# An audio tower: where SyncE issues the load of the next x and of the dense heads' ranks

**Profile.** The page is one execution under the profiler, slowest core; times in us unless marked ns, Lnnn a source line. Parts: engine busy times, 40 slices in busy tenths (PEclk is TensorE's granted clock), DMA queues, the critical chain, the costliest instruction groups (busy, mean ns, idle before and its releaser), DMA issues.

```text
span 13392.5 us, 199714 instructions
## 1 busy us (share of the span) xinstructions
PE 10757.0 (80%) x51504; PEld 7043.5 (53%) x51504; DVE 8089.6 (60%) x28967; ACT 6117.6 (46%) x15423; POOL 6336.8 (47%) x6180
## 2 busy tenths in 40 slices
PE   3778787887878878788787878878788787888888
PEld 2445555555545555455555555545455554555555
DVE  7766656566565656656566565665656566565332
ACT  1445444454444444444454444544444454445542
POOL 2575444445444444454554444454455454445520
PEclk7889888898888978888898888988889798888975
DMA  0343333333333333333333333333333333333310
GB/s 21 110 120 94 86 97 86 91 88 93 89 86 96 84 89 95 84 96 86 90 94 87 96 85 92 88 97 87 83 99 89 85 94 85 96 86 110 105 51 6
DMA packets 628347, 1171.11 MB, mean 87 GB/s; under 512 B 224705, under 2 KB 258146, under 8 KB 626090
## 3 DMA queue, kind: packets, MB, share of 16 engines
q1 hardware_dynamic: 430522, 753.93, 19.0%
q0 software_dynamic: 196608, 403.05, 12.1%
HBM read 1133.11 MB, written 23.09 MB: 86 GB/s over the span
## 4 chain that ended last, share of the span: by engine, by line
PE 58%; DVE 15%; ACT 13%; issue 11%; DMA 2%; SPq 1%; POOL 0%; DVEq 0%; ACTq 0%; POOLq 0%
PE ps L1277 14%; PE ps L1344 6%; ACT ring L984 5%; PE ps L1263 4%; PE ps L1265 4%; PE ps L1264 4%; PE ps L1357 3%; PE ps L1240 3%; PE ps L1346 3%; ACT pp L1057 3%; PE ps L1481 3%; PE ps L1467 2%; DVE kv L1850 2%; DMA rank<-rank_scratch 2%; PE ps L1368 2%
## 5 line engine op out<-in xcount | busy, mean ns | idle before, releaser
L890 POOL DMA_INDIRECT ring<-in_kv_rows,row_i x6144 | 6310.8, 1027 | 6521.1 <-DVE kv L1850 4540.8
L992 ACT ACTIVATE share<-ps 128x384 f32<-128x384 f32 (+1 forms) x4096 | 1947.9, 480 | 4376.6 <-PE ps L1265 4363.6
L1277 PE MATMUL ps<-share,chunk 128*128 128x384 f32 (+1 forms) x8192 | 3654.1, 531 | 279.4 <-ACT share L992 276.4
L1277 PEld LDWEIGHTS ps<-share,chunk 128*128 128x128 f32 x8192 | 1614.5, 215 | 686.7 <-issue 371.9
L984 ACT ACTIVATE ring<-ring,row_w 128x128 f32<-128x128 f32 x6144 | 1932.9, 390 | 14.0 <-DMA ring<-in_kv_rows,row_i 14.0
L1932 DVE TENSOR_REDUCE nmax<-ps 128x1 f32<-128x128 f32 (+5 forms) x768 | 477.6, 622 | 1851.4 <-PE ps L1346 1849.2
L1263 PE MATMUL ps<-upper,pair_of 128*128 128x384 f16 (+1 forms) x4096 | 1461.4, 357 | 161.0 <-DVE out_of L1875 160.8
L1850 DVE TENSOR_REDUCE kv<-ring 128x128 f32<-128x2048 f32 x384 | 1405.1, 3659 | 179.0 <-ACT ring L984 179.0
L1264 PE MATMUL ps<-lower,pair_of 128*128 128x384 f16 (+1 forms) x4096 | 1456.3, 356 | 0.0
L1265 PE MATMUL ps<-out_of,barred 128*128 128x384 f16 (+1 forms) x4096 | 1452.3, 355 | 0.0
L1875 DVE TENSOR_TENSOR out_of<-rank,bar 128x716 f16<-128x716 f16 (+1 forms) x2048 | 1077.6, 538 | 546.5 <-DMA rank<-rank_scratch 490.8
(11 more groups left out here) (337 smaller groups left out, 14553.7 us busy)
## 6 DMA issues: line engine op xcount, KB each, us to landing
rank<-rank_scratch SPq DMA_DIRECT2D x2048, 192.0 KB
chunk<-in_kv_chunks SPq DMA_DIRECT2D x1024, 256.0 KB
ring<-in_kv_rows,row_i POOLq DMA_INDIRECT x6144
bar<-bar_scratch SPq DMA_DIRECT2D x256, 48.0 KB
pp<-turn_scratch SPq DMA_DIRECT2D x16, 768.0 KB
kt<-in_w_aug SPq DMA_DIRECT2D x16, 520.0 KB
v<-in_w_t SPq DMA_DIRECT2D x16, 512.0 KB
bar_scratch<-codes SPq DMA_DIRECT2D x96, 64.0 KB
```

Source lines behind the costliest of these rows:

```text
L890: g.indirect_dma_start(ring[:, slot, r, :], None, kv_rows, bass.IndirectOffsetOnAxis(ap=row_i[:, t, k:k + 1], axis=0)).then_inc(gathered[s ...
L992: a.activation(share[q % 2][:, 0:w], bank(EXPO + q % 2, w), ACT.Exp, scale=1.0 / SCALE).then_inc(share_ready, 1)
L1277: last = mm(bank(ACC, w), chunk[q // GROUP % 2][:, q % GROUP, :], share[q % 2][:, 0:w], start=(c == 0), stop=(c == CHUNKS - 1))
```

**Starting point.**

- median of 3 runs: 13389.83 us (13384.79 to 13390.67)
- profiled execution, its own time: 13394.15 us
- profiled execution, span: 13392.5 us
- PE busy: 10757.0 us, 80%
- DVE busy: 8089.6 us, 60%
- ACT busy: 6117.6 us, 46%
- chain that ended last: PE 58%, DVE 15%, ACT 13%, issue 11%, DMA 2%, SPq 1%
- mean granted TensorE clock: 0.845

**Computes.**

```
h = tok(x)                                  # sliding windows of 8 rows, einsum, relu -> (16, 742, 64)
h = h + lru(norm(h))                        # linear recurrence along the rows
h = h + pk_attention(norm(h))               # below
h = h + lsh_attention_and_mlp(norm(h))
h = h + experts(h)                          # 16 experts, top 2

def pk_attention(x):                        # 8 heads, 64 x 64 product keys, top 16
    q = (x @ Wq).reshape(b, n, 8, 64) * 64 ** -0.5
    scores, index = top16_of_product_keys(x @ Wq_pk, pk_keys)
    k = einsum('bnhk,bnhkd->bnhd', softmax(scores), keys_table[index])
    v = einsum('bnhk,bnhkd->bnhd', softmax(scores), values_table[index])
    return causal_attention(q, k, v) @ Wo
```

**Patch.** SyncE issues the load of x for batch b+1 right behind the store of h1 of batch b, no longer at the start of the stage that reads it; the array of x gets a seventeenth batch, a copy of the first, which the last such load reads. Ranks two groups ahead are loaded at the first step of a group and the chunks two groups ahead at the second; before, both were loaded at the second step.

```diff
-    B, L, _ = x.shape
-    N = L - TAPS
+    B, N, _ = out.shape
+    L = N + TAPS
...
             def stage_a(b, beat):
-                if not is_first(b):
-                    sp.wait_ge(h1_ready, after(h1_ready, b - 1))
-                load_x(b)
+                if is_first(b):
+                    load_x(0)
                 for k in range(10):
                     beat(f"a{k}")
                 sp.wait_ge(h1_ready, after(h1_ready, b))
                 sp.dma_start(h1_dram[bass.ds(b, 1), :, :, :].rearrange("o p t c -> (o p) t c"),
                              h1a[:, :, :]).then_inc(a_stored, 16)
+                load_x(b + 1)
                 sp.wait_ge(n1t_ready, after(n1t_ready, b))
...
                 u, k = divmod(s, STEPS_U)
                 if k == 4 and u + 1 < UNITS:
                     load_bar(i, u + 1)
-                g, last = divmod(s + 1, GROUP // STEP)
-                if last == 0 and g + 1 < GROUPS_B:
-                    load_ranks(i, g + 1)
-                    load_chunks(i, g + 1)
+                g, second = divmod(s, GROUP // STEP)
+                if g + 2 < GROUPS_B and second:
+                    load_chunks(i, g + 2)
+                elif g + 2 < GROUPS_B:
+                    load_ranks(i, g + 2)
...
             sp.wait_ge(turns_loaded, after(turns_loaded, B))
+            sp.wait_ge(x_loaded, after(x_loaded, B))
...
-        x=np.asarray(x), filt=np.asarray(L0_tok_filt).T, w_k=np.asarray(L0_tok_W_k), b_k=row(L0_tok_b_k),
+        x=np.concatenate([np.asarray(x), np.asarray(x)[:1]]), filt=np.asarray(L0_tok_filt).T, w_k=np.asarray(L0_tok_W_k), b_k=row(L0_tok_b_k),
```

**After the run.** The edit saved 0.67% of the run time.

The changed kernel took 13301.69 us (median of four runs, 13294.24 to 13309.78) against 13390.25 us of the kernel before (13384.79 to 13401.53): the ratio is 0.9933, 95% interval 0.9916 to 0.9950, or 89 us less. The direction was forecast, with less than half the size.

What follows compares the result with a forecast made beforehand. The prediction took TensorE to carry most of the chain of waits, so only time spent waiting for a load could be won. Its sum was 13390 - 27 (ranks) - 5 (x) = 13358 us, range 13310 to 13392.

Steps and rivals of the forecast that it cites:

- A rank load comes earlier only where SyncE holds it behind another wait between the two steps of a group: SyncE's queue: order of ranks, chunks and bar loads stays; one such place per turn that someone feels, before the experts.
- Before the experts VectorE's stall of 5.44 us ends: Ranks go ahead of the codes; gate's matmuls limit the gain to 1.68 us of 5.44, 27 us over 16 turns.
- The load ahead of the expert weights is eased too: Ranks ahead of the expert weights: load eased, but next ranks stay behind a chunk and a bar; nothing counted.
- Moving x wins some 5 us: Before TensorE transposes x: only 17.2 us of idle time, in three turns, ends on the load; some 5 us won.
- The way to the other side: x's load mid-stage ahead of a rank load costs 2 us each turn, 13420 us; slower by over 0.2% given 0.06.

**Why the forecast had the direction right and the size too small.**

The kernel was forecast at 13358 us, 32 us less than before; it took 13301.69 us, 89 us less, outside the range.

**The main cause.** Two loads of ranks in each turn pass waits that used to hold them in SyncE's program. With those two loads moved and nothing else, the kernel was 69 us faster, beside 83 us for the whole change on the same chip. The one ahead of the codes' store is worth 48 us alone, the one ahead of the attention's end 29 us. Most of the first is not time waited but the clock: of the 3.5 us won at that place in a turn, 1.1 are TensorE's wait, and 2.4 are matmuls that run at 2.4 instead of 1.2 GHz. In one such turn TensorE's wait before the experts went from 2.05 to 0.81 us, and the granted clock, which had been at 1.2 GHz for 10.2 us behind it, stayed at 2.4.

- *A rank load comes earlier only where SyncE holds it behind another wait between the two steps of a group.* Right. Where no wait lies between, the order of the queue is unchanged, and VectorE still stands 407.7 us for ranks in the changed kernel, of 490.8 us. Two loads moved alone gave 69 us, all 62 with x left as before 56 us, beside different sets of runs of the kernel before.

- *Before the experts VectorE's stall of 5.44 us ends, and 1.68 us of it are won, since the gate's matmuls end no sooner; 27 us over 16 turns.* The mechanism was right and the bound was fair: the wait won there is 1.1 us a turn in the mean of 13 turns. The size failed, because the term was the wait alone and put the clock at nothing. The same stretch wins 3.5 us, and the other 2.4 us are matmuls that run at 2.4 instead of 1.2 GHz. Eight of the 13 turns before showed a stretch at the lower level there, none after (3 of 13, shorter ones, in a second execution). The forecast read that place in one turn, and it was one of the five in which the clock held. Nor are there 16 such turns: the codes of a following batch stand there in 14.

- *The load ahead of the expert weights is eased too, but the next ranks stay behind a chunk and a bar, so it counts nothing.* This step failed. The next ranks are issued no earlier, that much held, but in the turn compared in detail VectorE has them 2 us earlier, since the 384 KB of the group before are no longer in the queue ahead of them. In the mean TensorE gains 4.6 us there (1.7 of it by the clock), and gives 2.5 back at the LSH part's input, which VectorE makes: 2.1 us net a turn. With this one load moved and nothing else the kernel took 13359.50 us, 29 us less. In the turn from which the forecast took its lines, only 0.2 us are won here, the least of the 13.

- *Moving x wins some 5 us.* Not refuted: with x moved alone the kernel took 13393.47 us, ratio 0.9995 (0.9986 to 1.0004), which holds anything from 5 us more to 19 us less. What TensorE waits for before it transposes x is mostly the turn of the loop; that idle time went from 188.5 to 173.3 us with the whole change, counted for weight loads and matmuls together. The 17.2 us of waits for x lay in two turns and not in three: 7.2 us in the first, which are left (7.1), and in the second one wait of 5 us, counted twice.

- *The way to the other side, x's load ahead of a rank load costing 2 us a turn,* did not come: the first 520 us of a turn, in which x's load now stands, are 0.3 us shorter in the mean of 13 turns.

The sum by measured terms: 3.5 us in each of 14 turns and 2.1 us in each of the 15 in which an attention ends beside dense steps are 81 us, and the two sets of runs gave 83 and 89. What the move of x adds to that stays open.

The Trainium skill has the clock's part in "TensorE: Matmul & The Clock Gate", section "HAM oscillation — how this bites in real kernels": waits inside a loop can send the clock down in every round, so that the cost is paid again each time. The trace agrees in part: before the experts the clock was down in 8 of 13 turns of the kernel before, for up to 10.2 us, and not in the other five.

**What to carry to other kernels.**

In a program that issues all transfers in order, look for the waits that stand between a load's earliest possible issue and its place; only those loads gain by moving, and a trace shows which ones somebody waits for. Price a moved load twice: by the stall that it ends, and by what the loads behind it gain when its bytes are out of their way. And where TensorE's wait is cut, read the granted clock of the stretch behind it, over several turns of the loop and not one: in one turn here 1.24 us less of waiting went with 4.6 us less of slow matmuls.

**What the hardware showed that was not expected.**

Before the experts, a wait of TensorE of 2.05 us, 7 us behind one of 1.32 us, was followed by 10.2 us at 1.2 GHz; with the second wait at 0.81 us the clock stayed at 2.4 GHz. But in two other turns it stayed there behind waits of 2.24 and 2.36 us, so the wait's length does not settle it. In the kernel before, the turns fall into those with 10.2, 6.8, 3.4 and 0 us at the lower level, though the work is the same, and the length of this stretch varies by 6 us between them (16.2 to 22.4 us); in the changed kernel's first profiled execution it lies between 15.6 and 16.3 us. Whole turns of the kernel before vary by 12 us (804.5 to 816.9).
